# A gate row carried through the expert queue, and a closing pass of two additions

### What does this kernel compute?

```python
mod = (silu(c) @ wmod).reshape(16, 6, 1, 128)
sa, ca, ga, sb, cb, gb = (mod[:, n] for n in range(6))     # ga, gb pushed away from zero
h = layernorm(x) * (1 + ca) + sa
x = x + ga * attention(h)
h = layernorm(x) * (1 + cb) + sb
n = rmsnorm(h)
w, e = top_k(softmax(n @ router), 2)                        # w scaled to sum 1
moe = sum over k of w[k] * down[e[k]] @ (silu(gate[e[k]] @ n) * (up[e[k]] @ n))
x = x + gb * (h + alpha * moe)
```

### What was edited?

The queue's row grows from 130 to 258 elements: the batch's gate row (128 elements of 4 bytes) follows the weight and the destination. SyncE loads the gate rows of a batch into the tile `pl` once per batch, 4 copies in each partition, and GpSimd waits for them ahead of its copy of the destinations. The expert block multiplies by the weight and the gate row in one VectorE instruction. The closing pass has no multiplication any more, and its second addition is on VectorE instead of GpSimd. Destinations are numbered p * 32 + tile, so that one partition's rows of a chunk lie side by side in ydram. The load of gba is gone.

```diff
-PAYW = D + 2
+PAYW = 2 * D + 2
...
+            def load_gates(u):
+
+                need(sp, scat[par(u)], half(u) * (DMA * 4))
+                row = modrow[col(u), 4 * D:5 * D].rearrange("(o k) d -> o k d", o=1).to_broadcast([P, 2 * T, D])
+                gates = pl[:, par(u), :, :, D + 2:PAYW].rearrange("p t k d -> p (t k) d")
+                sp.dma_start(gates, row).then_inc(gate_in[par(u)], DMA)
...
                     queries_out(f)
                     stack(kdram, stk, stk_in, "k_out", f)
                     stack(qdram, stq, stq_in, "q_out", f)
+                if norm:
+                    load_gates(u)
...
-            sp.wait_ge(s["pv_done"], 4 * B)
-            gb_rows = modrow[:, 4 * D:5 * D].rearrange("(o b) d -> o b d", o=1)
-            sp.dma_start(gba[:, :, :], gb_rows.to_broadcast([P, B, D])).then_inc(s["gba_in"], DMA)
...
-            yv = ydram.rearrange("(k n p) d -> p k n d", p=P, k=2)
+            yv = ydram.rearrange("(k p n) d -> p k n d", p=P, k=2)
...
-                    ts(ysb[:, slot(b), :], YP[b[1] % 2][:, 0:D], xb[:, slot(b), D:D + 1], None, ALU.mult)\
+                    stt(out=ysb[:, slot(b), :], in0=YP[b[1] % 2][:, 0:D], scalar=xb[:, slot(b), D:D + 1],
+                        in1=xb[:, slot(b), D + 2:PAYW], op0=ALU.mult, op1=ALU.mult)\
                         .then_inc(s["y_ready"], 1)
...
-                for m in range(bch):
-                    y = ybuf[0][:, c0 + m * T * D:c0 + (m + 1) * T * D].rearrange("p (t d) -> p t d", d=D)
-                    last = tt(y, y, gba[:, n * bch + m:n * bch + m + 1, :].to_broadcast([P, T, D]), ALU.mult)
-                last.then_inc(s["sum2"], 1)
+                tt(xall[:, c0:c1], xall[:, c0:c1], ybuf[0][:, c0:c1], ALU.add).then_inc(s["sum3"], 1)
...
                 if route:
                     apart(pool)
                     need(pool, s["pl_ready"], num(q) + 1)
+                    need(pool, gate_in[par(q)], (half(q) + 1) * DMA)
...
-                G.tensor_tensor(xall[:, c0:c1], xall[:, c0:c1], ybuf[0][:, c0:c1], ALU.add).then_inc(s["sum3"], 1)
...
-                c[:, C_IDS + 2 * (T * b + t) + k] = (k * NTOK + b * S + t * P + p).astype(np.int32).view(np.float32)
+                c[:, C_IDS + 2 * (T * b + t) + k] = (k * NTOK + p * NT + T * b + t).astype(np.int32).view(np.float32)
```

More of the change, by code:

```diff
@@ L198, in adaln_kernel @@
             mif_ready oh_ready tot_ready dif_ready ex_ready rank_done pos_ready bank_free pd_ready destf_ready
-            den_ready q_out k_out dest_ready c0_ready id_ready scat0 scat1""".split()
+            den_ready q_out k_out dest_ready c0_ready id_ready scat0 scat1 gate_in0 gate_in1""".split()
         s = {n: sem(n) for n in names}
@@ L202, in adaln_kernel @@
         bc_in, scat = [s["bc_in0"], s["bc_in1"]], [s["scat0"], s["scat1"]]
+        gate_in = [s["gate_in0"], s["gate_in1"]]
         DMA = 16
@@ L282, in adaln_kernel @@
         ysb = sb("ysb", [P, XBUF, D])
-        gba = stq[:, :, :, :].rearrange("p a j n -> p (a j n)").rearrange("p (b d) -> p b d", d=D)
         NCH = 8
@@ L290, in adaln_kernel @@
         GUB, XP, YP = (SC[:, 0:2, :], SC[:, 2:4, :]), (OB, FA), (FB, BK)
-        names2 = """table_step table_ready pad_ready padded z_wgu wgu_ready gba_in xt_done xts_ready gu_done
+        names2 = """table_step table_ready pad_ready padded z_wgu wgu_ready xt_done xts_ready gu_done
             sg_ready hid_ready y_done y_ready yin0 yin1 yin2 yin3 yin4 yin5 yin6 yin7
-            sum1 sum2 sum3 out_done""".split()
+            sum1 sum3 out_done""".split()
         s.update({n: sem(n) for n in names2})
@@ L459, in _ @@
                 for k in range(2):
-                    sp.dma_start(ybuf[k][:, n * TCH * D:(n + 1) * TCH * D].rearrange("p (t d) -> p t d", d=D),
-                                 yv[:, k, n * TCH:(n + 1) * TCH, :]).then_inc(s[f"yin{n}"], DMA)
+                    sp.dma_start(ybuf[k][:, n * TCH * D:(n + 1) * TCH * D],
+                                 yv[:, k, n * TCH:(n + 1) * TCH, :].rearrange("p n d -> p (n d)"))\
+                      .then_inc(s[f"yin{n}"], DMA)
             for n in range(NCH):
@@ L1043, in step @@
                     need(dve, yscat[slot(b)], uses(b) * DMA)
-                    ts(ysb[:, slot(b), :], YP[b[1] % 2][:, 0:D], xb[:, slot(b), D:D + 1], None, ALU.mult)\
+                    stt(out=ysb[:, slot(b), :], in0=YP[b[1] % 2][:, 0:D], scalar=xb[:, slot(b), D:D + 1],
+                        in1=xb[:, slot(b), D + 2:PAYW], op0=ALU.mult, op1=ALU.mult)\
                         .then_inc(s["y_ready"], 1)
             block_steps(dve, step)
-            dve.wait_ge(s["gba_in"], DMA)
-            bch = TCH // T
+            dve.wait_ge(s["base_ready"], B)
             for n in range(NCH):
```

### Where does the old version spend its time?

One profiled execution on the slowest core, in us unless ns is written; L12 is line 12 of the kernel. 1 busy time (PEld: TensorE's weight loads), 2 busy tenths in 40 slices (PEclk: granted clock), 3 DMA queues, 4 the chain that ended last, 5 costly groups with the idle time before them and its releaser, 6 DMA issues. The chain is left out here.

```text
span 504.2 us, 12542 instructions
## 1 busy us (share of the span) xinstructions
PE 385.2 (76%) x3935; PEld 313.8 (62%) x3936; DVE 312.9 (62%) x976; ACT 268.9 (53%) x467; POOL 250.1 (50%) x306
## 2 busy tenths in 40 slices
PE   3539977988889888988879412999999999999100
PEld 1226655655667565765556312899999999999100
DVE  2516998776876777777876670455455544555283
ACT  1417767756686566756565212656565665565000
POOL 3100566557655675557676572244444443444353
PEclk9958999877997788877976655999999999999755
DMA  8365656655555654656435414322222122221393
GB/s 273 58 147 138 153 140 167 139 144 137 111 129 133 148 122 109 141 142 150 101 96 214 196 38 103 98 60 67 62 56 68 50 58 66 59 57 45 95 305 110
DMA packets 56002, 59.04 MB, mean 117 GB/s; under 512 B 7167, under 2 KB 48128, under 8 KB 55712
## 3 DMA queue, kind: packets, MB, share of 16 engines
q1 hardware_dynamic: 51648, 50.15, 39.8%
q0 software_dynamic: 4320, 8.47, 5.1%
HBM read 34.81 MB, written 24.23 MB: 117 GB/s over the span
## 5 line engine op out<-in xcount | busy, mean ns | idle before, releaser
L675 ACT ACTIVATE pt<-SC 128x1536 f32<-128x1536 f32 x64 | 92.9, 1451 | 60.1 <-PE SC L500 59.8
L1152 POOL DMA_INDIRECT ydram<-ysb,xb x71 | 69.8, 982 | 96.2 <-DVE ysb L1044 94.9
L642 PE MATMUL SC<-xTs,wgu 128*128 128x128 f32 x852 | 109.2, 278 | 1.9 <-DVE xTs L1033 1.0
L642 PEld LDWEIGHTS SC<-xTs,wgu 128*128 128x128 f32 x852 | 101.8, 194 | 3.6 <-issue 3.3
L1126 POOL DMA_INDIRECT queue<-pl,dest x64 | 68.9, 1077 | 50.8 <-issue 49.9
L865 DVE SCALAR_TENSOR_TENSOR pt<-pt,cst 128x1024 f32<-128x1024 f32 x64 | 78.6, 1229 | 15.6 <-ACT pt L675 15.5
L522 PE MATMUL OB<-pt,va 128*32 128x256 f32 (+1 forms) x1024 | 59.1, 352 | 34.3 <-DVE pt L867 34.3
L500 PE MATMUL SC<-stq,stk 24*128 24x256 f32 (+1 forms) x1024 | 73.5, 410 | 12.9 <-DMA stq<-qdram 10.6
L500 PEld LDWEIGHTS SC<-stq,stk 24*128 24x128 f32 x1024 | 55.8, 224 | 28.8 <-DMA stq<-qdram 11.1
L779 ACT ACTIVATE wgu<-gu,ws 128x704 f32 x71 | 62.1, 875 | 19.3 <-issue 19.3
L786 ACT ACTIVATE sg<-SC 128x384 f32<-128x384 f32 x71 | 34.8, 490 | 58.2 <-PE SC L642 57.1
(11 more groups left out here) (150 smaller groups left out, 603.1 us busy)
## 6 DMA issues: line engine op xcount, KB each, us to landing
stk<-kdram SPq DMA_DIRECT2D x64, 96.0 KB
stq<-qdram SPq DMA_DIRECT2D x64, 96.0 KB
xb<-queue SPq DMA_DIRECT2D x71, 65.0 KB, 1.9
kdram<-rope SPq DMA_DIRECT2D x32, 128.0 KB
qdram<-rope SPq DMA_DIRECT2D x32, 128.0 KB
bc<-modrow SPq DMA_DIRECT2D x16, 256.0 KB, 3.4
pt<-ydram SPq DMA_DIRECT2D x16, 256.0 KB, 5.1
gu<-gup SPq DMA_DIRECT2D x1, 2816.0 KB, 12.0
```

The source lines that it names most:

```text
L642: last = mm(GUB[b[1] % 2][:, n, c * P:(c + 1) * P], wgu[:, b[1] % 2, n, c * P:(c + 1) * P], xTs[:, b[1] % 2, :], start=True, stop=True)
L675: af(pt[:, j, :, 0:S + P], SC[:, :, 0:S + P], ACT.Exp, scale=SCALE).then_inc(s["exp_done"], 1)
L1152: G.indirect_dma_start(ydram, bass.IndirectOffsetOnAxis(xb[:, slot(b), D + 1:D + 2].bitcast(u32), 0), ysb[:, slot(b), :], None, bounds_che ...
```

### How long did it take before?

| what | before |
|---|---|
| time, median of three runs (lowest to highest) | 506.97 us (506.42 to 508.6) |
| the profiled execution's own time; its span | 506.0 us; 504.2 us |
| busy: TensorE, VectorE, ScalarE, GpSimd | 385.2, 312.9, 268.9, 250.1 us |
| load of 128 queue rows, 65 KB, issue to landing | 1.9 us |
| load of a batch's modulation rows (bc), 256 KB, issue to landing | 3.4 us |
| load in the closing pass, 256 KB, issue to landing | 5.1 us |

### What did the forecast say?

The prediction took a closed GpSimd–SyncE ring to bound the attention stretch and TensorE the expert blocks: 507 + 62 + 10 + 1 - 8 = 572 us, set to 562 for possible slack, range 528 to 584.

### What happened to the run time?

Run time went up by 21.1%.

The changed kernel takes 615.31 us (median of 9 runs, 612.19 to 618.33) against 508.14 us for the kernel before (median of 10 runs): ratio 1.2113, 95% interval 1.2083 to 1.2143. The profiled execution has a span of 612.7 us against 504.2 us, +108.5 us.

What follows compares the result with a forecast made beforehand.

Steps and rivals of the forecast that it cites:

- the ring: Attention stretch: GpSimd waits for gates SyncE issues behind bc, which waits for GpSimd's xall addition; +62 us over about eleven batches.
- the length of the ring: Attention stretch: 4.0 us to bc, 12.5 for bc, stores and stacks, 4.8 for gates; 21.3 us per batch, not 15.6.
- The first stall: Start of the attention stretch: GpSimd's first wait for the gates costs about 5 us, once.
- The allowance for slack: Whole kernel: other engines' slack may take up part of the loss, so 562 us was said instead of 572.
- The gates behind the expert weights: Gate loads queued behind the loads of the expert weights cost about 5 us.
- The closing pass: End of kernel: longer pieces, two multiplies and GpSimd's turn gone; 22 us in place of 30.5, -8 us.
- The expert blocks and the boundary: Expert blocks: TensorE-bound, so wider row and second multiply stay hidden; last scatter at the boundary may cost 1 us.
- The other side: Attention stretch: gates land before GpSimd asks, only the closing pass counts, 499 us; faster by over 0.5% given 0.10.

### Why the prediction missed the size

Forecast were 562 us with a range of 528 to 584; measured were 615.31. The direction and the mechanism held, the time lies 31 us above the range. The step that failed is the length of the ring: the landing of the gate load was put at some 4 us and took 8.6.

**The ring: right.** The forecast was that GpSimd would wait for gates which SyncE issues only behind a bc that itself waits for GpSimd's addition into xall, so that every round grows. This is the main cause of the slowdown: the eleven rounds from the first copy of destinations to the twelfth went from 16.18 to 25.07 us each, +98 us. GpSimd's waits for the gates, 201.5 us in the changed kernel, fell to 14.1 us when nothing but the place of the gate load in SyncE's queue was changed, and the kernel then took 504.26 us. With the load left alone and only GpSimd's wait moved behind its addition into xall it took 531.9 us. That the wider queue rows and the gate traffic would be the cost is thereby out: both runs carry all of it.

**The length of the ring: the step that failed.** A round was put at 21.3 us. Its terms and what one round of the changed kernel showed:

| term | forecast | measured |
|---|---|---|
| gates landed, to the issue of bc | 4.0 us | 2.61 us |
| bc, stores and stacks, to the issue of the gates | 12.5 us | 13.98 us |
| issue of the gates, to GpSimd's copy | 4.8 us | 8.58 us |

The mis-sized term is the landing of the gates, taken as "some 4 us" from two other loads of 256 KB (3.4 and 5.1 us). Those two read otherwise: the closing pass reads different rows, and bc reads its 2 KB row 128 times, while the gate load reads one and the same 512 B 512 times. With the row held four times in DRAM, so that each place is read 128 times, the landing fell from 8.6 to 3.9 us, the round to 20.74 us and the kernel to 555.92 us. That this lies near the forecast is partly luck, as other terms offset each other there: the eleven rounds cost 50 us more than before, the first stall 15, and the last four rounds gave back 9. Cutting the load in four with one source changed nothing (612.62 us). So the assumption of 4 us holds for the load from four places, and the number of reads of one place accounts for the 59 us between the two kernels. The round before was also taken a little short: one round of 15.6 us, where eleven took 16.18 us on average.

The Trainium skill's page "DMA: Bandwidth & Descriptors", section "Rules for kernel authors", says that an outermost dimension of fewer than 16 entries confines a DMA to at most that many engines. It doesn't explain this load: its outermost dimension is the 128 partitions, as it is in the four loads that were no faster, and as in the load from four places that was.

**The first stall: too small.** It was counted with 5 us and moved the first copy from 71.40 to 86.88 us, +15.5 us: its gate load was issued only at 78.29 and landed 8.6 us later.

**The allowance for slack: wrong for the rounds.** The sum was 572 us, and 10 us were taken off because other engines' slack might take up part of it. In the eleven rounds none did. GpSimd holds the product wog that TensorE needs, and rstd, so its wait reaches the others within the round: TensorE sat idle 74.1 us for wog, and not at all in the kernel before. A little came back behind them: the thirteenth and the fourteenth copy followed after 11.6 and 13.7 us, in place of 13.6 and 15.4.

**The gates behind the expert weights** were counted with 5 us; the last four rounds, in which this happens, became 2.0 us longer in all. What held the gates there was another wait than the queue (the chain of waits, start us, us, what):

```profile
383.25 15.38 DMA queue<-pl,dest
398.64 9.08 DMA pl<-modrow
```

SyncE may load gates into a half of `pl` only when the scatters of the batch two earlier, which read that half, have landed. The last of these took 15.4 us to land while the expert weights were loading, and SyncE waited 19.3 us. The forecast had no such wait. It also remains when the gate load is issued first: there the last four rounds took 57.1 us in place of 51.0, which takes most of what the closing pass gains: that kernel was 4 us faster than the one before, not 9.

**The closing pass: right.** Forecast 22 us in place of 30.5, measured 21.4 in place of 30.5.

**The expert blocks and the boundary: right.** VectorE's multiplication with two factors takes 345 ns, as the one with one factor did, and the stretch went from 164.1 to 164.8 us. The boundary ahead of it grew by 1.5 us, for 1 us forecast.

**The other side,** 499 us if the gates landed before they were asked for, was not what happened, but it is nearly what the run with the load issued first gave: 504.26 us.

### What carries over to other kernels?

When a wait is added to an engine that works in order, walk the ring: does what it now waits for stand, in its issuer's queue, behind something that waits for this same engine? If so, the period is the sum of the whole ring and slack elsewhere helps little; the cure here was the order of issue, with all the bytes kept. The Trainium skill's page "DMA: Bandwidth & Descriptors", section "Rules for kernel authors", advises to issue a DMA early and to wait on its semaphore late; the runs agree, as issuing earlier gave back 111 us and waiting later 83 us. And price a broadcast load from DRAM by how often it reads one place, not by its bytes. Look also at what the load overwrites: a tile with two halves closes a second ring, through the scatters that read it.

### What did the runs show of the hardware that was not expected?

**Reading one place.** The transfers of the changed kernel between 206 and 211 us, when hardly anything but the gate load is under way (busy tenths of the DMA engines and GB/s, in 40 slices):

```profile
DMA  1111111111111300011111112111111111111410
GB/s 45 45 33 45 45 41 49 41 41 49 49 33 37 45 0 0 20 45 45 41 45 49 41 49 45 33 41 45 49 41 49 41 41 49 33 41 45 41 4 4
```

The same from 206.4 to 210.3 us with four places to read from:

```profile
DMA  4991991784918439599989989974211100000000
GB/s 126 294 210 42 252 252 42 210 252 126 378 42 184 100 84 168 131 189 210 194 163 179 194 210 263 231 173 100 68 58 42 37 5 0 0 0 0 0 0 0
```

With one place the rate stays at about 44 GB/s but for a short pause, which is one piece of 512 B every 11.6 ns (512 / 44), while the engines show one tenth busy; with four places, from 208.1 to 209.0 us, it is 163 to 263 GB/s. The counts of pieces, for these two windows and for the bc load of the kernel before (157.8 to 159.7 us):

```profile
DMA packets 384, 0.19 MB, mean 38 GB/s; under 512 B 9, under 2 KB 384, under 8 KB 384
DMA packets 625, 0.51 MB, mean 130 GB/s; under 512 B 53, under 2 KB 565, under 8 KB 625
DMA packets 144, 0.26 MB, mean 138 GB/s; under 512 B 16, under 2 KB 16, under 8 KB 144
```

In the first, 375 pieces of 512 B (384 - 9) took 5.0 us, 13 ns each with the pause. In the third, the 128 pieces of 2 KB (144 - 16) that bc reads from one place took 1.9 us, 15 ns each. So in these two loads the pieces of one place followed each other at nearly the same pace, whether they were of 512 B or of 2 KB. At bc's 15 ns, 512 reads of one place come to 7.7 us, an estimate from the trace before the change alone; the gate load took 8.6 us to land. That the repeated read of one place is the cause follows from two runs: four loads from the one place left the time at 612.62 us, one load from four places brought it to 555.92 us. What in the memory or on the way to it limits such reads was not found.

**What the stall did to TensorE.** Stretches of one round of the changed kernel (us, busy time of each engine with the number of instructions, granted clock, DMA share, GB/s):

```profile
189.40:203.38 13.98, 13.20 (x106) 8.08 (x109) 9.24 (x30) 7.51 (x15) 5.82 (x7) 0.50 0.59 149
203.38:206.00 2.62, 2.62 (x40) 1.93 (x36) 2.31 (x10) 2.00 (x6) 0.00 (x0) 0.97 0.48 125
206.00:211.96 5.96, 0.67 (x16) 0.26 (x8) 0.00 (x0) 1.40 (x1) 0.00 (x0) 0.87 0.14 35
211.96:214.56 2.60, 1.80 (x12) 1.80 (x12) 0.42 (x1) 0.00 (x0) 2.35 (x6) 0.50 0.00 0
```

TensorE stands nearly still from 206.00 to 211.96 and is then granted 0.50 of its clock (1.2 GHz). The round before shows how it goes on: TensorE works at that level from 189.40 to 203.38 and only then is back near 2.4 GHz (0.97). Over the whole execution it was busy 436.4 us in place of 385.2 with the same 3,935 instructions, and 388.2 us once the gate load was issued first. The low clock follows from the stall and goes with it, but in rounds in which the chain of waits passes over TensorE it also lengthens the ring: there 16 matmuls of the scores took 1.64 us (at 271.11, clock 0.50), and 0.94 us at 180.42, at a clock of 1.00. How much of the 1.5 us by which the stores and stacks ran over their forecast is due to this was not run apart.
